# Two constant operands of VectorE in PSUM instead of SBUF, in the message pass of a graph network

### What does this kernel compute?

```python
row, col = (edge_index[0], edge_index[1])
msg_in = jnp.concatenate([x[row], edge_attr], axis=-1)
h = msg_in @ W1 + b1                                      # 256 wide
h = jax.nn.gelu(_layernorm(h, g1, be1), approximate=False)
msg = h @ W2 + b2
agg = jax.ops.segment_sum(msg, col, num_segments=x.shape[0])
...
```

### What does the change do?

A PSUM bank of 512 columns is taken for the message pass. At its start DVE copies `be1` (256 columns) and the ramp (64 columns) into it, and waits for both. The three places where DVE reads these constants (L616, L625, L635) then name the copy in PSUM. The other operands stay where they were, in SBUF.

```diff
+        ps_const = ctx.enter_context(nc.psum_tensor("msg_ps_const", [P, 512], F32))
+        iota, be1 = ps_const[:, H:H + WIN], ps_const[:, 0:H]
...
         def _(dve):
+            nc.vector.tensor_copy(iota, m["iota"][:, :]).then_inc(held, 1)
+            nc.vector.tensor_copy(be1, m["be1b"][:, :]).then_inc(held, 1)
+            dve.wait_ge(held, 2)
...
-                nc.vector.tensor_tensor(onehot[:, k, :, :], m["iota"][:, None, :].broadcast_to([P, TG, WIN]),
+                nc.vector.tensor_tensor(onehot[:, k, :, :], iota[:, None, :].broadcast_to([P, TG, WIN]),
                                         m["place"][:, bass.ds(s * TG, TG)][:, :, None].broadcast_to([P, TG, WIN]),
                                         ALU.is_equal).then_inc(placed, 1)
...
                     out=hid[:, k, t, 0:H], in0=rows[:, k, t, 0:H], scalar=rstd[:, k % 2, t:t + 1],
-                    in1=m["be1b"][:, :], op0=ALU.mult, op1=ALU.add)
+                    in1=be1, op0=ALU.mult, op1=ALU.add)
...
-                nc.vector.tensor_tensor(h, h, m["be1b"][:, None, :].broadcast_to([P, CHUNK, H]), ALU.add).then_inc(
+                nc.vector.tensor_tensor(h, h, be1[:, None, :].broadcast_to([P, CHUNK, H]), ALU.add).then_inc(
                     scaled, 1)
```

More of the change, by code:

```diff
@@ L473, in message_pass @@
         (ea_done, joined, stat, var_ok, newton, multiplied, scaled, activated, placed, summed,
-         ones_set) = own = semaphores(
+         ones_set, held) = own = semaphores(
             nc, m, "msg", ["ea_done", "joined", "stat", "var_ok", "newton", "multiplied", "scaled", "activated",
-                           "placed", "summed", "ones_set"])
+                           "placed", "summed", "ones_set", "held"])
         store, load, add, stored, added, win_sems = window_add(nc, ctx, sh, m, "msg", m["acc"], HC, summed, RING,
```

### What does the profiler show before the change?

One profiled execution on the slowest core, in us unless ns is written; L12 is line 12 of the kernel. 1 busy time (PEld: TensorE's weight loads), 2 busy tenths in 40 slices (PEclk: granted clock), 3 DMA queues, 4 the chain that ended last, 5 costly groups with the idle time before them and its releaser, 6 DMA issues. The chain is left out here.

```text
span 10055.4 us, 175479 instructions
## 1 busy us (share of the span) xinstructions
PE 8267.2 (82%) x42333; PEld 4414.8 (44%) x42333; DVE 5707.0 (57%) x16858; ACT 3036.8 (30%) x4832; POOL 5722.9 (57%) x5564
## 2 busy tenths in 40 slices
PE   5887788887887788886888885899999759999982
PEld 3444444444444444443444444444444334444441
DVE  5777777777777777776999997311111131111114
ACT  2333333333333333332999994100000020000001
POOL 1777777777777777774000000566666437666660
PEclk9999999999999999998999997999999879999995
DMA  6555555555555555554555554777877658777783
GB/s 197 155 156 154 153 153 154 154 154 156 154 153 154 153 154 156 154 154 114 225 222 229 220 228 157 255 250 249 257 249 251 158 184 258 251 249 252 249 220 107
DMA packets 1010089, 1922.26 MB, mean 191 GB/s; under 512 B 242343, under 2 KB 843680, under 8 KB 996513
## 3 DMA queue, kind: packets, MB, share of 16 engines
q1 hardware_dynamic: 620614, 1075.64, 31.1%
q0 software_dynamic: 266496, 757.95, 28.3%
q10 hardware_dynamic: 122560, 83.43, 3.0%
HBM read 1535.57 MB, written 380.84 MB: 191 GB/s over the span
## 5 line engine op out<-in xcount | busy, mean ns | idle before, releaser
L507 POOL DMA_INDIRECT msg_rows<-table,msg_idx x3232 | 3497.7, 1082 | 988.4 <-issue 858.1
L980 POOL DMA_INDIRECT conv_rows<-conv_table,conv_idx x2304 | 2205.7, 957 | 2812.2 <-DMA conv_idx<-in_src 1752.6
L1015 PE MATMUL conv_ps_dense<-conv_adj,split 128*128 128x484 bf16 x14112 | 3026.7, 373 | 150.7 <-DMA conv_adj<-counts 82.2
L523 PE MATMUL msg_ps_e<-wm,msg_ea_t 128*128 128x288 f32 x6464 | 2054.0, 454 | 901.0 <-DVE msg_rows L562 883.7
L1015 PEld LDWEIGHTS conv_ps_dense<-conv_adj,split 128*128 128x128 bf16 x14112 | 1351.8, 97 | 1698.8 <-issue 150.8
L523 PEld LDWEIGHTS msg_ps_e<-wm,msg_ea_t 128*128 128x128 f32 x6464 | 1186.5, 201 | 1708.7 <-DVE msg_rows L562 1316.7
L562 DVE TENSOR_TENSOR msg_rows<-msg_rows,msg_ps_e 128x576 f32<-128x576 f32 x1616 | 1210.1, 749 | 1099.3 <-DMA msg_rows<-table,msg_idx 993.1
L535 PE MATMUL msg_ps_sum<-msg_hid,msg_onehot 128*64 128x257 f32 x6464 | 1652.1, 400 | 12.8 <-ACT msg_hid L738 12.8
L1038 DVE TENSOR_TENSOR cols<-cols,conv_ps_dense 128x11 f32 x2112 | 352.7, 167 | 1928.2 <-DVE cols L1038 1295.5
L881 PE MATMUL count_ps<-count_marks,count_rows 128*128 128x363 bf16 x6336 | 1143.6, 320 | 204.7 <-ACT count_held L892 152.2
L729 ACT ACTIVATE msg_hid<-msg_rows,msg_rstd 128x256 f32<-128x256 f32 x1616 | 686.0, 496 | 1875.9 <-DVE msg_rstd L610 1865.2
(11 more groups left out here) (210 smaller groups left out, 3273.5 us busy)
## 6 DMA issues: line engine op xcount, KB each, us to landing
conv_adj<-counts SPq DMA_DIRECT2D x1344, 423.5 KB
counts<-count_held SPq DMA_DIRECT2D x96, 2964.5 KB, 8.6
msg_ea_t<-in_ea_t SPq DMA_DIRECT2D x404, 128.0 KB
msg_ea_n<-in_ea_n SPq DMA_DIRECT2D x404, 128.0 KB
msg_rows<-table,msg_idx POOLq DMA_INDIRECT x3232, 3.3
conv_rows<-conv_table,conv_idx POOLq DMA_INDIRECT x2304
msg_window<-acc ACTq DMA_DIRECT2D x404, 64.2 KB
acc<-msg_window ACTq DMA_DIRECT2D x404, 64.2 KB
```

The source lines that it names most:

```text
L507: nc.gpsimd.indirect_dma_start(rows[:, k, t, :], None, m["table"], bass.IndirectOffsetOnAxis(idx[:, k * TG + t:k * TG + t + 1], axis=0)).t ...
L523: last = nc.tensor.matmul(ps_e[:, c % 2, j, 0:TV], ea_t[:, k, t // QK, :], m["wm"][:, t % QK, :], start=True, stop=True)
L980: nc.gpsimd.indirect_dma_start(rows[:, r, t, :], None, m["conv_table"][layer], bass.IndirectOffsetOnAxis(idx[:, r * TG + t:r * TG + t + 1] ...
L1015: last = nc.tensor.matmul(ps_dense[k][:, 0:dense], m["split"][:, c * CH_B + b, q * D:(q + 1) * D], adj[:, n % A_RING, :, :, b * SW:(b + 1) ...
```

### How fast was the old version?

| What | Value |
|---|---|
| Time, median of 3 | 10017.82 us (10006.69 to 10031.22) |
| Profiled execution: its time, its span | 10057.12 us, 10055.4 us |
| Message pass in the span | from about 150 us to about 4,660 us |
| 1,500 us of it (2,500 to 4,000 us): POOL busy | 1171.37 us, 1,079 gathers |
| PE busy in the same stretch | 1207.76 us, granted clock 0.95 |
| DVE busy in the same stretch | 1108.20 us |
| ACT busy in the same stretch | 520.28 us |
| DMA engines in the same stretch | 0.58 busy, 154 GB/s |

### What was predicted before the run?

The prediction took POOL's gathers to bound the message pass; 10018 - 437 for stretching removed + 50 for remaining stretching and PE gave about 9630 us, range 9570 to 9760 us.

### Faster or slower?

Faster: a run takes 4.2% less time than it did.

The changed kernel takes 9594.02 us, the median of 4 runs (9591.76 to 9597.43), beside 10020.93 us for the kernel before (10006.69 to 10031.22, 4 runs). The ratio is 0.9575, with a 95% interval of 0.9559 to 0.9592: 4.25% faster, 427 us.

What follows compares the result with a forecast made beforehand.

Steps and rivals of the forecast that it cites:

- The message pass goes at the pace of POOL: Message pass: 3232 gathers busy 3497.7 us plus 988.4 us idle between them, together 4486 us, the length of the pass.
- The stretching is worth 437 us, all on the path: Gathers of the message pass: busy 3497.7 us less 3232 x 0.947 us, a saving of 437 us.
- DVE keeps POOL from SBUF while it reads two operands there: Gathers starting inside L635 (two SBUF operands) take 2.09 us; inside L562 (one operand from PSUM) 0.94 us.
- as if it had begun only then: A gather starting inside L635 ends 0.82 us after L635 ends, read as starting only at that end.
- DVE's instructions keep their length: Changed DVE instructions should take as long as before, since L562 takes 749 ns for 576 columns with a PSUM operand.
- The strongest way to end slower: DVE reads the repeated PSUM row 1.5 times slower, adding some 1.9 us per group: about 10140 us; chance of slower 0.03.
- Some stretching stays, an estimated 30 us: L568 and the small Newton steps still read two SBUF operands, estimated at 30 us of remaining stretching.
- PE has little to spare, an allowance of 20 us: PE's work per group is 8.9 us of the expected 10.0, so another 20 us is allowed.
- the allowance of 50 us: Added to the forecast sum: 30 us for stretching that stays and 20 us for PE.

### Why was the prediction right, and where its sum was off?

The main cause: while VectorE runs an instruction with two tensor operands in SBUF, a gather that GpSimd starts is held until the instruction is over, and the message pass goes at the pace of the gathers. With be1 and the ramp in PSUM, the 3,232 gathers are busy 3056.2 us instead of 3497.7, and the kernel takes 9594.0 us instead of 10020.9. With the same copies made into a new SBUF tile instead, the kernel took 10043.5 us beside 10043.9 of the kernel before on the same chip.

Four VectorE instructions had two long SBUF operands before the change: the one-hot (the ramp compared with the edges' places), the scaling (rows times reciprocal deviation, plus be1), the shift (be1 added to 512 columns) and the product of rows and edge attributes, 128x256, which the change leaves alone.

The Trainium skill, page "SBUF — State Buffer", section "Who interferes with whom", says that a DVE instruction with two SBUF inputs contends with a GpSimd instruction that reads SBUF, and that one with at most one SBUF input does not, outside certain modes. The runs agree: of the gathers that started inside the shift between 1,500 and 3,500 us, 157 of 161 took over 1.0 us with two SBUF operands and none of 170 with one.

- **The message pass goes at the pace of POOL.** Right. The idle time before the gathers stayed at 988 us, about 0.3 us each, while their busy time fell by 441.5 us, and the pass became 440.9 us shorter.
- **The stretching is worth 437 us, all on the path.** Right: 441.5 us of busy time went, taken from the mean (1082 to 946 ns) with the median where it was. Reading median against mean gave the size before anything was built; the timeline gave the culprit.
- **DVE keeps POOL from SBUF while it reads two operands there.** Right, and shown in both directions. With the ramp alone read from SBUF again the gathers were busy 95.4 us more and the kernel took 9704.7 us; with be1 alone, 204.7 us more and 9802.4 us. An added sum of 512 columns, whose result nothing reads, cost about 80 us more with two SBUF operands than with one. Only the words "as if it had begun only then" go too far: a held gather ended 0.82 us after the instruction that held it, and a gather alone takes 0.95 us.
- **DVE's instructions keep their length.** Right: 476, 681 and 678 ns instead of 477, 685 and 676. The strongest way to end slower, a slower read of the repeated row from PSUM, did not occur.
- **Some stretching stays, an estimated 30 us.** Too much. With both constants in PSUM, 5 of 1,600 gathers started inside the product, for a stretch of 0.5 us in 2,000. The kernel before could have told: there it was 2.0 us in 2,000, some 4.5 us over the pass. The small 128x16 steps that compute the reciprocal deviation have two SBUF operands as well and take 0.17 us. As a held gather ends 0.82 us after the end of the instruction, such a step can keep it for 0.99 us at most, and it takes 0.95 alone. The product is not harmless in itself: with the ramp back in SBUF 27 of 43 gathers that started inside it took over 1.0 us. That they rarely meet in the changed kernel is a matter of its rhythm.
- **PE has little to spare, an allowance of 20 us.** Not needed. PE was busy 86% of 1,500 us of the pass afterwards, and even with a further 0.67 us of DVE work per group the kernel took 9603.2 us.

So the step that was mis-sized is the allowance of 50 us. It measured near nothing: without it the sum gives 10018 - 437 = 9581 us, against 9594 measured and 9630 predicted.

### What carries over to other kernels?

Where GpSimd issues indirect gathers and sets the pace, compare the mean of the gathers with their median; the difference times their number is what something does to them. Then look in the timeline at what VectorE runs when a long one starts, and count how many tensor operands it reads from SBUF. Here a constant operand moved to a free PSUM bank cost one copy, changed next to nothing for VectorE, and took the hold away. It pays most to change all such instructions together: the ramp alone in SBUF cost 95 us of gather time and be1 alone 205, both together 441.5. A part of the difference is that two of them in a row can hold a gather through both.

### What did the runs show of the hardware that was not expected?

- The hold is lopsided, but VectorE is made to wait too. The first lines are of a kernel with one more sum of 512 columns per group (L631, both operands in SBUF), the second of the kernel before:

```profile
1836.82 0.95 POOL L513 DMA_INDIRECT msg_rows<-table,msg_idx  x1 [0.30 <-issue]
1836.85 0.70 DVE L631 TENSOR_TENSOR msg_extra<-place,zeros 128x512 f32<-128x512 f32 x1
```

```profile
2502.36 0.74 DVE L635 TENSOR_TENSOR msg_hid<-msg_hid,be1b 128x512 f32<-128x512 f32 x1
2502.38 0.95 POOL L507 DMA_INDIRECT msg_rows<-table,msg_idx  x1 [0.30 <-issue]
```

Here the gather takes its usual 0.95 us, and the VectorE instruction is longer: 701 ns, where the median is 674, and 745 ns, where it is 685. In the whole pass of the kernel before, 61 gathers started between 0.03 us ahead of a shift and 0.02 us into it. For 49 the gather was held; the other 12 took their usual time, and these 12 shifts took 694 to 745 ns and ended 0.72 or 0.73 us after the start of the gather. In the kernel after, where a shift has one operand in PSUM, there are 20 such meetings: no gather was held, and the shifts took 681 to 684 ns. The most that a gather cost an instruction of VectorE in the kernel before was 0.07 us (a product of 497 ns, median 425); the most that VectorE cost a gather was 1.14 us. The Trainium skill, page "SBUF — State Buffer", section "SBUF: two separate sides", says that whichever of the two starts first has the shared ports for the whole instruction and the other blocks. That fits where VectorE comes first; where the gather came first, VectorE waited under 0.1 us and not for the 0.95 us of the gather.

- The order of the starts in the trace does not settle who waits. In the kernel with the added sum in SBUF, one gather that started 0.08 us before the sum took 0.95 us (at 2000.42 us); another, also 0.08 us before it, took 1.58 us:

```profile
427.62 1.58 POOL L513 DMA_INDIRECT msg_rows<-table,msg_idx  x1 [0.30 <-issue]
427.70 0.67 DVE L631 TENSOR_TENSOR msg_extra<-place,zeros 128x512 f32<-128x512 f32 x1
```

Of 100 gathers that started in the 0.22 us ahead of the sum, 37 were held until its end. What decides between them stays open.

- Instructions in a row do not all pass the hold on. A gather that started in the first of two shifts waited for the end of the second (2.09 us), yet a scaling with two SBUF operands, four in a row, held gathers by at most 0.27 us (57 of 94 over 1.0 us, longest 1.21). Why a gather slips in between two scalings and not between two shifts stays open.
